# A two-stream kernel: scan rounds moved between the parts of the large products, the rest of the y stream moved into the third attention

### What does this kernel compute?

```python
x = _L0(x, ctx)        # y stream: norm, token shift, mixes, r k v g, and per head (32 heads of 8):
                       #   s_t = k_t v_t + w_t * s_(t-1); att_t = r_t . (u * k_t v_t + s_(t-1))
                       #   att = group norm over each head's 8; x += (att * silu(g)) @ Wo.T
                       #   norm, shift, x += sigmoid(xr @ Wr.T) * (relu(xk @ Wk.T)**2 @ Wv.T)
x = _L1(x, ctx, mask)  # x stream: attention 1 (32 query heads, 8 key heads), @ Wo, norm
x = _L2(x, ctx, mask)  # norm, attention 2 (16 heads), @ cproj, norm, gelu(@ fc + b) @ proj + b, residual
x = _L3(ctx, x, mask)  # attention 3 (16 heads, 128 keys), @ out_w, rms norm, gelu(@ m1 + b) @ m2 + b, residual
```

### What does the change do?

The four large products become four segments each: fc and m1 by two column blocks of 128 a part, proj and m2 by half of the contraction for one block of tokens a part. Their arithmetic is the same. In ORDER, round 0 of the scan stands behind step 3 of attention 2; round 1 starts in the norm behind attention 2 (x_out2); rounds 2 and 3 and the sums of rounds 1 to 3 stand between the parts of fc and proj and behind x_kc3. y_mean, y_var, y_gate, y_wo, y_turn2 and the two mixes stand between the steps of attention 3, and y_kv behind the first part of m1.

```diff
+def parts_of(segment, first=0, last=3):
+
+    return [f"{segment} {k}" for k in range(first, last + 1)]
...
 ORDER = [
     "x_turn2", "y_norm", "x_qkv1", "y_turn", *steps_of(1, 0, 1), "y_shift", *steps_of(1, 2, 3), "y_maa",
     *steps_of(1, 4, 4), "y_x5 0", *steps_of(1, 5, 5), "y_x5 1", *steps_of(1, 6, 6), "y_x5 2", *steps_of(1, 7, 7),
     "y_proj 0", "y_x5 3", *steps_of(1, 8, 9), "y_x5 4", *steps_of(1, 10, 11), "x_half1", *steps_of(1, 12, 12),
-    "y_proj 1", *steps_of(1, 13, 13), "x_out1", "y_proj 2", "x_kv2", "x_turn3", "y_rep 0", "x_q2", "y_proj 3",
-    *steps_of(2, 0, 1), "y_rep 1", "y_p 0", *steps_of(2, 2, 3), "y_col 0", "y_rep 2", "y_p 1", *steps_of(2, 4, 4),
-    "y_col 1", "y_rep 3", *steps_of(2, 5, 6), "y_p 2", *steps_of(2, 7, 7), "y_bonus", *steps_of(2, 8, 8), "x_half2",
-    "x_out2", "y_p 3", "y_col 2", "y_col 3", "x_turn4", "y_mean", "x_fc", "y_var", "x_proj", "y_gate", "x_kc3",
-    "x_turn5", "y_wo", "x_qkv3", *steps_of(3, 0, 2), "y_turn2", *steps_of(3, 3, 4), "y_mix_k", *steps_of(3, 5, 6),
-    "y_mix_r", *steps_of(3, 7, 11), "x_half3", *steps_of(3, 12, 13), "x_out3", "y_rk", "x_turn6", "y_kv", "x_m1",
-    "x_m2",
+    "y_proj 1", *steps_of(1, 13, 13), "x_out1", "y_proj 2", "x_kv2", "x_turn3", "x_q2", "y_proj 3",
+    *steps_of(2, 0, 3), "y_rep 0", *steps_of(2, 4, 6), "y_p 0", "y_bonus", *steps_of(2, 7, 8), "x_half2",
+    "x_out2", "y_rep 1", "y_col 0", "x_turn4", "x_fc 0", "y_p 1", "x_fc 1", "y_rep 2", "x_fc 2", "y_col 1",
+    "x_fc 3", "y_p 2", "x_proj 0", "y_rep 3", "x_proj 1", "y_col 2", "x_proj 2", "y_p 3", "x_proj 3",
+    "x_kc3", "y_col 3", "x_turn5", "x_qkv3", "y_mean", *steps_of(3, 0, 0), "y_var", *steps_of(3, 1, 2), "y_gate",
+    *steps_of(3, 3, 3), "y_wo", *steps_of(3, 4, 6), "y_turn2", *steps_of(3, 7, 8), "y_mix_k", *steps_of(3, 9, 10),
+    "y_mix_r", *steps_of(3, 11, 11), "x_half3", *steps_of(3, 12, 13), "x_out3", "y_rk", "x_turn6", "x_m1 0",
+    "y_kv", *parts_of("x_m1", 1, 3), *parts_of("x_m2"),
 ]
...
-        "x_turn4": [("xn4T",)], "x_fc": [("fc", m) for m in range(MI // MH)], "x_proj": [("proj",)],
-        "x_half3": [("out3",)], "x_turn6": [("xn6T",)], "x_m1": [("m1", m) for m in range(MI // MH)], "x_m2": [("m2",)],
...
-            if kind == "x_m2":
+            if segment == "x_m2 0":
                 turn["x"] += 2
...
-            def x_fc(j):
+            def x_fc(j, k):
+                if k > 0:
+                    return
                 pool.wait_ge(sig["z_ready_x"], nth(j, "z_ready_x", 3 * NP))
                 residual(b_tok, b_tok, "L2_xattn_proj_b")
...
-            def hidden(j, name, bias):
+            def hidden(j, name, bias, k):
                 table(GELU_TANH)
-                for k in range(MI // MH):
-                    act.wait_ge(*full(j, name, k))
-                    for e in range(MH):
-                        m = MH * k + e
-                        ins = act.activation(hT[:, m], bank(name, k)[:, e * T:(e + 1) * T], ACT.Gelu_apprx_tanh,
-                                             bias=bias[:, m:m + 1])
-                    ins.then_inc(drains(name, k), 1)
-
-            def x_fc(j):
-                hidden(j, "fc", fc_b)
+                act.wait_ge(*full(j, name, k))
+                for e in range(MH):
+                    m = MH * k + e
+                    ins = act.activation(hT[:, m], bank(name, k)[:, e * T:(e + 1) * T], ACT.Gelu_apprx_tanh,
+                                         bias=bias[:, m:m + 1])
+                ins.then_inc(drains(name, k), 1)
+
+            def x_fc(j, k):
+                hidden(j, "fc", fc_b, k)
...
-            def hidden(j, name, w):
-                for k in range(MI // MH):
-                    pe.wait_ge(*spare(j, name, k))
-                    for e in range(MH):
-                        m = MH * k + e
-                        ins = columns(bank(name, k)[:, e * T:(e + 1) * T], lambda c: w[:, c, m * P:(m + 1) * P],
-                                      lambda c: xT[:, c])
-                    ins.then_inc(fills(name, k), 1)
-
-            def x_fc(j):
-                pe.wait_ge(*taken(j, "xn4T"))
-                hidden(j, "fc", fc_w)
-
-            def mlp_product(j, name, w, hidden_of):
-
-                pe.wait_ge(*spare(j, name))
-                for p in range(NP):
-                    for m in range(MI):
-                        if p == 0 and m % MH == 0:
-                            pe.wait_ge(*taken(j, hidden_of, m // MH))
-                        ins = pe.matmul(bank(name)[:, p * E:(p + 1) * E], hT[:, m, p * P:(p + 1) * P], w[:, m],
-                                        start=m == 0, stop=m == MI - 1)
-                ins.then_inc(fills(name), 1)
-
-            def x_proj(j):
-                mlp_product(j, "proj", proj_w, "fc")
+            def hidden(j, name, w, k):
+                pe.wait_ge(*spare(j, name, k))
+                for e in range(MH):
+                    m = MH * k + e
+                    ins = columns(bank(name, k)[:, e * T:(e + 1) * T], lambda c: w[:, c, m * P:(m + 1) * P],
+                                  lambda c: xT[:, c])
+                ins.then_inc(fills(name, k), 1)
+
+            def x_fc(j, k):
+                if k == 0:
+                    pe.wait_ge(*taken(j, "xn4T"))
+                hidden(j, "fc", fc_w, k)
+
+            def mlp_product(j, name, w, hidden_of, part):
+
+                if part == 0:
+                    pe.wait_ge(*spare(j, name))
+                p, first = part // 2, part % 2 * MI // 2
+                for m in range(first, first + MI // 2):
+                    if p == 0 and m % MH == 0:
+                        pe.wait_ge(*taken(j, hidden_of, m // MH))
+                    ins = pe.matmul(bank(name)[:, p * E:(p + 1) * E], hT[:, m, p * P:(p + 1) * P], w[:, m],
+                                    start=m == 0, stop=m == MI - 1)
+                if part == 3:
+                    ins.then_inc(fills(name), 1)
+
+            def x_proj(j, part):
+                mlp_product(j, "proj", proj_w, "fc", part)
...
-            def x_m1(j):
-                pe.wait_ge(*taken(j, "xn6T"))
-                hidden(j, "m1", m1_w)
-
-            def x_m2(j):
-                mlp_product(j, "m2", m2_w, "m1")
+            def x_m1(j, k):
+                if k == 0:
+                    pe.wait_ge(*taken(j, "xn6T"))
+                hidden(j, "m1", m1_w, k)
+
+            def x_m2(j, part):
+                mlp_product(j, "m2", m2_w, "m1", part)
...
-            def x_proj(j):
-                add_product(j, "proj", b_tok, 3)
+            def x_proj(j, part):
+                if part == 3:
+                    add_product(j, "proj", b_tok, 3)
```

More of the change, by code:

```diff
@@ L141, in psum_plan @@
         "x_half2": [("cproj",)],
-        "x_turn4": [("xn4T",)], "x_fc": [("fc", m) for m in range(MI // MH)], "x_proj": [("proj",)],
+        "x_turn4": [("xn4T",)], **{f"x_fc {m}": [("fc", m)] for m in range(MI // MH)}, "x_proj 0": [("proj",)],
         "x_turn5": [("x5T",)], "x_kc3": [("k3", c) for c in range(C)], "x_qkv3": [("q3",)] + [("v3", p) for p in range(NP)],
-        "x_half3": [("out3",)], "x_turn6": [("xn6T",)], "x_m1": [("m1", m) for m in range(MI // MH)], "x_m2": [("m2",)],
+        "x_half3": [("out3",)], "x_turn6": [("xn6T",)], **{f"x_m1 {m}": [("m1", m)] for m in range(MI // MH)}, "x_m2 0": [("m2",)],
         "y_turn": [("crow",), ("xn1T",)], "y_maa": [("maa",)], **{f"y_x5 {n}": [("x5", m)] for n, (m, _) in enumerate(MIX)},
@@ L991, in x_turn6 @@
                 per_chunk(j, ("xn6T",), lambda c: xT[:, c], lambda c: dict(scale=col(3, "postnorm_w", c)))
-            def x_m1(j):
-                hidden(j, "m1", m1_b)
+            def x_m1(j, k):
+                hidden(j, "m1", m1_b, k)
             run(act, {"y_norm": y_norm, "y_wo": y_wo, "x_out1": x_out1, "x_out2": x_out2, "x_out3": x_out3, "y_turn": y_turn, "y_maa": y_maa, "y_proj": y_proj, "y_rep": y_rep, "y_mean": y_mean,
@@ L1705, in x_out3, with x_m2 @@
                 norm(j, c_tok, z_tok, "x", 4, EPS6, rms=True)
-            def x_m2(j):
-                add_product(j, "m2", b_tok, 5)
+            def x_m2(j, part):
+                if part == 3:
+                    add_product(j, "m2", b_tok, 5)
             run(dve, {"y_norm": y_norm, "y_shift": y_shift, "y_x5": y_x5, "y_proj": y_proj, "y_bonus": y_bonus,
```

### What did one profiled run look like?

How to read it: one execution, slowest core, us unless ns; L and a number is a source line. 1 busy time by engine, 2 the same in 40 slices (tenths; PEclk the granted TensorE clock), 3 DMA queues, 4 the chain that set the end, 5 groups by cost and what they waited for, 6 DMA issues and landing times.

```text
span 2707.3 us, 44369 instructions
## 1 busy us (share of the span) xinstructions
PE 2334.9 (86%) x15364; PEld 1548.1 (57%) x15364; DVE 1343.0 (50%) x2579; ACT 1193.9 (44%) x2492; POOL 832.1 (31%) x651
## 2 busy tenths in 40 slices
PE   4688988888888898988899888888988899888878
PEld 3356555565566555655565556555655565556645
DVE  2464454546545464454546545464454645545443
ACT  2344434445444444444445444444444444444343
POOL 3242241323313342242323313332142422423222
PEclk8699999999999999999999999999999999999999
DMA  6000000000000000000000000000000000000000
GB/s 171 13 5 5 17 5 17 1 10 12 5 17 5 12 6 5 17 5 15 3 5 17 5 17 1 13 9 5 17 5 13 5 5 17 5 17 1 5 1 5
DMA packets 82574, 34.76 MB, mean 13 GB/s; under 512 B 61892, under 2 KB 81640, under 8 KB 82408
## 3 DMA queue, kind: packets, MB, share of 16 engines
q1 hardware_dynamic: 80676, 30.85, 4.5%
q10 hardware_dynamic: 1732, 1.27, 0.2%
HBM read 27.91 MB, written 4.19 MB: 12 GB/s over the span
## 4 chain that ended last, share of the span: by engine, by line
PE 49%; issue 25%; DVE 17%; ACT 5%; POOL 4%; DVEq 0%; POOLq 0%; ACTq 0%
PE bank L1032 19%; PE bank L1374 5%; DVE mx L1636 4%; PE bank L1295 3%; PE bank L1085 3%; PE bank L1184 3%; PE bank L1257 3%; DVE probs L1640 3%; DVE scan L1575 2%; PE bank L1407 2%; PE bank L1317 2%; DVE scan L1568 2%; PE bank L1054 2%; POOL b_tok L660 1%; DVE sx L1515 1%
## 5 line engine op out<-in xcount | busy, mean ns | idle before, releaser
L700 POOL TENSOR_TENSOR arena<-arena,head 128x512 f32<-128x512 f32 (+1 forms) x224 | 351.1, 1593 | 673.5 <-ACT arena L775 380.7
L898 ACT ACTIVATE probs<-probs 128x512 f32<-128x512 f32 x320 | 201.4, 629 | 371.4 <-DVE probs L1640 371.1
L1636 DVE TENSOR_REDUCE mx<-bank 128x8 f32<-128x512 f32 (+1 forms) x320 | 219.2, 685 | 139.4 <-PE bank L1257 84.5
L1184 PEld LDWEIGHTS bank<-ident,probs 128*128 128x128 f32 x1280 | 146.2, 144 | 234.9 <-issue 114.2
L775 ACT ACTIVATE probsT<-bank 128x512 f32<-128x512 f32 x320 | 188.5, 589 | 182.7 <-PE bank L1184 181.5
L1184 PE MATMUL bank<-ident,probs 128*128 128x128 f32 x1280 | 211.3, 289 | 50.1 <-ACT probs L898 26.1
L1640 DVE TENSOR_TENSOR probs<-bank,mx 128x512 f32<-128x512 f32 x320 | 221.1, 691 | 19.1
L1627 DVE TENSOR_TENSOR b_tok<-bank,b_tok 128x512 f32<-128x512 f32 x64 | 44.2, 691 | 374.8 <-PE bank L1374 279.2
L675 POOL TENSOR_TENSOR scan<-scan,rT 128x512 f32<-128x512 f32 x128 | 188.8, 1494 | 120.5 <-DVE scan L1575 120.5
L1295 PE MATMUL bank<-arena,qT 128*64 128x512 f32 x768 | 207.1, 618 | 0.0
L754 ACT ACT_TABLE_LOAD x131 | 168.1, 1283 | 14.6 <-issue 12.3
(11 more groups left out here) (232 smaller groups left out, 4374.1 us busy)
## 6 DMA issues: line engine op xcount, KB each, us to landing
Kaug<-in_mask_Bx1xSxS_ff SPq DMA_DIRECT2D x64, 128.0 KB, 2.7
x_tok<-in_x SPq DMA_DIRECT2D x16, 256.0 KB, 2.7
ctx_tok<-in_ctx SPq DMA_DIRECT2D x16, 256.0 KB, 2.7
out<-b_tok SPq DMA_DIRECT2D x16, 256.0 KB, 2.2
m_w<-in_L_xattn_mlp_w SPq DMA_DIRECT2D x2, 1024.0 KB
fc_w<-in_L_xattn_fc_w SPq DMA_DIRECT2D x1, 1024.0 KB
proj_w<-in_L_xattn_proj_w SPq DMA_DIRECT2D x1, 1024.0 KB
crow<-in_ctx SPq DMA_DIRECT2D x32, 4.0 KB
```

Of the source, the lines that this page charges most:

```text
L700: pool.tensor_tensor(dst, src[:, None, :].to_broadcast([P, CH, n_keys]), head16[:, :, None].to_broadcast([P, CH, n_keys]), ALU.mult)\
L898: act.activation(slot, slot, ACT.Exp).then_inc(sig[f"exp{layer}"], 1)
L1184: ins = pe.transpose(bank("T", layer, n)[:, m * P:(m + 1) * P], probs[n % 3][:, m * P:(m + 1) * P], ident[:])
L1636: dve.tensor_reduce(top, scores, AX, ALU.max).then_inc(sig["vector_step_x"], own_x.one())
```

### What were the times without the change?

| | |
|---|---|
| time, median of 3 | 2715.45 us |
| profiled execution, its own time | 2709.05 us |
| its span | 2707.3 us |
| TensorE matmuls busy | 2334.9 us, 86% |
| VectorE busy | 1343.0 us, 50% |
| ScalarE busy | 1193.9 us, 44% |
| GpSimd busy | 832.1 us, 31% |
| chain that ended last | TensorE 49%, issue 25%, VectorE 17%, ScalarE 5%, GpSimd 4% |
| mean granted TensorE clock | 0.956 |

### What happened to the run time?

The edit cost 7.6% of the run time.

The changed kernel takes 2920.81 us (median of 4 runs, 2916.74 to 2926.79); the kernel before takes 2715.42 us beside it. The ratio is 1.0763, 95% interval 1.0736 to 1.0789: slower by 205 us. The direction was forecast, the size was not: 16 us were forecast, and 2768 was the upper end of the range.

A forecast was written before the change was run, and what follows sets the result against it. Attention 2 was taken as bound by VectorE's scan, not TensorE; attention 3 had little room. Terms 2.5 - 3.1 - 1.0 + 0.5 = -1.1 us a pair, over 15 pairs 16 us slower: 2731 us, range 2685 to 2768.

The forecast's parts named there:

- half clock behind attention 2: Projection behind attention 2, at granted clock 0.55: full clock returns 1.2 us; norm and fc lose 0.6 more of half clock and waiting.
- VectorE's in-order wait for the inverse deviation: Between scores 0 and 1 of attention 3: VectorE stands about 3.4 us while score banks are full.
- the one at the gate: In attention 3, at the gate of y: VectorE stands again, about 2 us.
- the one more table load: In attention 3: exponentials and y_var load different tables, 1.283 us each, one load more than before.
- The scores of attention 3: Attention 3's scores: 3.1 us lost a pair of tiles, beyond the moved products.
- The tail: From the end of attention 3's scores to its output product's end: 1.0 us lost, as shift and mixes end later.
- Attention 2 through the products of layer 3: Stretch from 1313.8 to 1340.2: shrinks by 7.6 us, net gain 2.5 us for each pair of tiles.
- The kv product between parts of m1: In m1, behind attention 3: placing the kv product between its parts returns 0.5 us a pair.

### Why was the prediction wrong?

**The main cause.** The kernel is 205 us slower because the group norm, gate, Wo product and second norm of y were taken from beside the large products and stand between the scores of attention 3, and more by what the holes in TensorE's work do to its clock than by the waits themselves. With the scan rounds put back in their old place the kernel still took 2908 us. With matmuls whose results nobody reads in TensorE's holes from attention 2 to m1 it took 2802 us, 118 us less (about 110 when each is set against the kernel before that ran beside it). These matmuls leave VectorE's wait for the inverse deviation at 3.36 us and its slow multiply at 2.21; the gate behind them did become shorter (0.98 us for 2.09). In the part of a pass that loses, from the q product of layer 2 to the end of m2, the mean is 111.3 us before, 125.4 changed and 115.0 with the holes filled. So 10.4 of the 14.1 us came back with the clock, and 3.7 stay. From attention 3's scores to the end of m2 the mean is 49.6 us before and 64.6 changed, 4.25 of that moved products, and filling gave 5.9 back; ahead of that it is 61.6 and 60.8 although those products left, and filling gave 4.5 back. In the whole time less came back than 15 times 10.4 us, since the rest of the pass then fell below full clock in 9 of 14 passes (54.5 us for 51.9).

The kernel before has half clock in the losing part too: its cproj product took 3.33 us where 8 such matmuls take 1.89 at full clock, and the stretch behind it 32.5 us in passes where its clock was 0.94, for 31.4 in those at 1.00, together 2.6 us in a pass with both. If 2.6 of the 10.4 us stand for half clock that was there before, some 8 of the 14.1 us are added half clock and some 6 added waits. This split is an estimate; a kernel before at full clock was not run.

**The step that failed: the clock.** The prediction saw half clock behind attention 2, booked it only as something the change would remove (1.2 us in the cproj product, part of 0.6 in the norm and at fc), and had no term for new half clock behind the waits that it forecast in attention 3. Both halves were wrong. The hole in attention 2 became 2.70 us and the clock 0.50 to 0.58 for the next 7 us; the stretch from the q product to the end of cproj took 24.75 us, where with the hole filled it took 21.9. In attention 3 a hole of 3.86 us was followed by 9 us at 0.50, and the tail and the first of m1 had half clock too. The Trainium skill, "TensorE: Matmul & The Clock Gate", section on HAM oscillation, describes a matmul kernel that waits for its data between bursts, is throttled in the wait, and so starts the next burst slow. The trace agrees for the hole of 3.86 us, 1.00 ahead of it and 0.50 behind it; that page's waits are longer than the 2.70 us of attention 2, behind which this trace shows half clock as well.

**The other steps.** VectorE's in-order wait for the inverse deviation was put at 3.4 us and took 3.36, the one at the gate at about 2 and took 1.68; the one more table load in each pass is there (131 loads became 146, 1283 ns each). With the clock held at 1.00 by the unread matmuls, the terms can be read by themselves, in means of 15 passes. The scores of attention 3 were put at 3.1 us beyond the moved products; they take 25.8 for 17.9, which without the 4.25 us of moved products is 3.7. The tail was put at 1.0 and took 1.0 (11.1 for 10.1). Attention 2 through the products of layer 3 was forecast to give 2.5 us net; it takes 56.3 us for 61.6, and without the 4.25 us of moved products that is 1.1. (The forecast was read from a pass that takes 62.7 us there; beside that pass it is 2.2.) The kv product between parts of m1 was to return 0.5 and returned nothing (21.7 for 21.6). So even at full clock 3.7 us a pass are lost where 1.1 were forecast: a second, smaller miss, 1.4 of its 2.6 us in attention 2 and the products behind it.

**A term that was too small.** The stall at the multiply was not only the tables. VectorE's multiply of two SBUF operands took 2.21 us, and the gate 2.09, where they took 0.69 and 0.68 before; both ran while GpSimd built key blocks (1473.38 to 1477.1 us against 1475.47 to 1477.7 for the multiply). A subtraction that reads its scores from PSUM kept 0.69 us beside GpSimd (at 1484.74). The times follow the overlap: with the group norm moved ahead of the products of layer 3 the multiply met no GpSimd work and took 0.69, and the gate lay 1.39 us beside it and took 1.34; with the holes filled it lay 1.02 us beside it and took 0.98. The Trainium skill, "SBUF — State Buffer", section on its two separate sides, says that a VectorE operation with two SBUF inputs and a GpSimd operation that reads SBUF take one port pair in turn, as an exclusive lock. By that rule the trace agrees: the multiply ended 0.5 us behind GpSimd's block. The 1.5 us that the multiply took longer are part of the hole's 3.86 us; no run took them away by themselves, as the one without them had no additional table load either.

**One hole cured alone.** The one wait for the inverse deviation, with its hole of 3.86 us and the half clock behind it, might have been the whole loss. Moving the two steps of the group norm ahead of the products of layer 3 took that hole away and made the scores 22.2 us for 28.7, and yet the kernel took 2868 us, 52 less. Ahead of the scores 3.2 us came back, 2.3 of them the moved products, and the other holes stayed: behind a wait of 1.76 us for the gate the scores still stood at a clock of 0.92, and the tail at 0.86. Curing one hole was not enough.

### What carries over to other kernels?

When a change moves work of an in-order engine to where TensorE waits for it, price the half clock behind the hole as well as the hole: here a hole of 3.9 us drew 9 us of half clock behind it. Unread matmuls in a hole tell clock from wait, if they are cut to the hole by the measured duration and write a bank that is free before the hole begins. Here a chain of short steps that hops between ScalarE, VectorE and TensorE cost less under a long product, as fc and proj covered it before, than between softmax steps that need the same engines in order.

### What did the hardware show beyond expectation?

- A hole of 2.70 us (attention 2) was followed by half clock, 0.50 to 0.58 over 7.3 us. The hole of 1.84 us in the tail of attention 3, the same length in every pass of the kernel whose two larger holes were filled to size, was followed by a tail between 0.65 and 0.86 in 14 of 15 passes and at 1.00 in one. So a hole of this length did not fix the clock behind it: passes of one execution with the same holes differ, and one pass is not enough to read a change of the clock.
- With one stretch held at full rate a later one can fall: with attention 3's scores at 1.00 by too many unread matmuls, its tail went from 12.6 to 14.0 us in the mean, and with all holes from attention 2 to m1 filled the rest of the pass, attention 1 above all, stood below full clock in 9 of 14 passes, for 2 of 14 in the changed kernel.
- Each float32 matmul of the source of 128 x 256 runs as two in the trace, 0.444 us at full clock.
- A VectorE operation with two SBUF inputs took 2.21, 2.09, 1.34 or 0.98 us for 0.69, the more the longer GpSimd worked beside it.
